# Expert preparation moved into the attention stage, and PE's attention program written out

## The chip, the cores and the metric

The kernel runs on one core of one Trainium2 chip. The metric is the device time of one execution in microseconds (us). Engines: PE (TensorE matmuls), PEld (its weight loads), DVE (VectorE), ACT (ScalarE), POOL (GpSimd) and SP (SyncE, which here only issues DMAs).

## The reference, cut to what matters

All values are float32. Input are two sets of 128 token sequences of length 128. Three stages follow one another:

```python
h = alignment(x, itok)                      # gradient of a soft Needleman-Wunsch score, [128, 128, 128]
h = h + attention(layernorm(h))             # 8 heads of 16, relative positions, T = D = 128
h = h + experts(layernorm(h))

# experts, per token:
normed = layernorm(x) * ln_g + ln_b         # x is itself already a layernorm of h
x_attn = normed @ attn_w.T + attn_b + x
hid = gelu(x_attn @ fc1_w[e].T + fc1_b[e])  # e by the token's place, not by its scores
y   = hid @ fc2_w[e].T + fc2_b[e]
out = gelu(y @ next_w.T + next_b)
```

The router's scores are computed in the reference but do not enter its result. `fc2` and `next` are both linear with nothing between them, so the kernel multiplies them once ("folds" them) and uses one matrix per expert.

## The kernel before, in words

There are three blocks of code, each with one program per engine. Between two blocks all engines meet at a barrier. Within a block the order of each engine's work is written by hand, and semaphores say what waits for what.

**Alignment** (lines 96 to 550) is left as it is, but for three small loads that are added to its list of constants.

**Attention** (lines 553 to 1250) goes over 16 groups of 8 sequences. `round_(g, s)` is one group on one engine, with eight steps b = 0 to 7, one per sequence. The work is deeply staggered: in step b, PE turns the centred scores of sequence b (`turn_s`), computes the content scores of sequence b + 2 and the position scores of b + 5 (`scores`), and multiplies the weights of b with the values (`weighted`). ACT copies the position scores out (`copy_f`), SP writes them to DRAM (`put_scores`) and reads them back shifted into the tile BD (`get_scores`). DVE adds BD to the content scores and takes the maximum (`add_scores`), POOL subtracts it (`centre`), ACT takes exponentials. Between these stand the pieces that prepare the next groups (norms, transposes, projections) and finish the last one (`turn_o`, `project`, `residual`). DVE's `residual` at L1181 produces the rows that are stored to `h2_dram`; POOL's `residual` at L759 runs once per group at b = 2. Where all 8 steps of a group are over, nothing stops: the stagger goes on into the next group.

`rounds` runs groups 0 and 1 as straight code, groups 2 to 11 in a loop of five passes over two groups each, and groups 12 to 15 again as straight code, on all five engines alike. In a loop the counts that the semaphores are compared with are computed from the loop's register.

At the start of attention DVE norms group 0 with POOL's help (`powers`); meanwhile PE has nothing to do, and runs two matmuls on the identity (L927) just ahead of its first real work. ACT then applies the norm (`apply_x`, L1002), PE turns the result (`turn_x`), and so on up to the first position scores (`position_alone`). I call this stretch the prologue.

**Experts** (lines 1254 to 1598) goes over 16 steps. Step k = 2e + s uses expert e and the rows of group e + 8s. For step 0 the block begins with all of this preparation, in a row: SP loads the rows (Hn), four small constants, the two halves of `fc2` (W2), then W1 and H3. PE multiplies W2 with nextT (`fold`, L1425), eight times, ACT copies each to WN (`keep`). DVE norms the rows, in two stages of moments and powers, to XF (normed once, L1555) and NN (normed twice, L1562); PE turns both (L1403), ACT copies them to XFT and NT (L1490), and PE multiplies NT with attnT (`project`, L1409). DVE then adds (`attended`) and also norms the rows of step 1 in full before it enters step 0. From `project(0)` on, the steps are a stream of matmuls.

The tiles of the three blocks share the memory: those of attention are given up before those of experts are made.

## Time and profile before

| | us |
|---|---|
| median of 3 runs | 1475.35 |
| lowest and highest | 1475.25, 1476.81 |
| the profiled execution | 1476.14 |
| its span, first to last instruction | 1474.2 |
| busy: PE, DVE, ACT, POOL | 1128.1, 1071.9, 758.6, 469.6 |
| mean granted TensorE clock | 0.910 |

The span is what the trace shows; the execution's time has 1.9 us more around it. A granted clock of 1.00 is 2.4 GHz, 0.50 is 1.2 GHz. All times below are counted from the span's start. Busy times overlap, since the engines work side by side; "idle before" is the time an engine stood still ahead of an instruction, with the work whose end released it.

### The profile page before, as it was taken

To read this page: it belongs to the slowest core of one execution; us is meant where nothing else is said; L and a number is where in the kernel's file an instruction comes from. 1 tells how busy PE (TensorE), PEld (TensorE's weight loads), DVE (VectorE), ACT (ScalarE), POOL (GpSimd) and SP (SyncE) were. 2 spreads that over 40 slices of the span, in tenths; PEclk is the share of its full clock that TensorE was granted. 3 is DMA by queue.
4 is the path that set the end of the run, shared out by engine and by line. 5 is a ranking of instruction groups with operands and counts; after the bars stand their busy time and mean duration, and the time that the engine had idled before them with its cause. 6 is when DMAs were issued, how large, how long until landed. Compare 5 with 4: busy or idle time off the path is not lost. (4 is left out here: it accounts for less than half of the span.)

```text
span 1474.2 us, 23574 instructions
## 1 busy us (share of the span) xinstructions
PE 1128.1 (77%) x7949; PEld 640.4 (43%) x7949; DVE 1071.9 (73%) x2678; ACT 758.6 (51%) x1122; POOL 469.6 (32%) x304
## 2 busy tenths in 40 slices
PE   5687888600002888888988889888896899999998
PEld 2333333200001455555555556555564544444443
DVE  4899999999994587778778877888764455554452
ACT  5433233300002677777777778777773444444443
POOL 0000000000002566666666676666643111111110
PEclk9999899955555799999999999999999899999999
DMA  4212111024423688888888988888884333333331
GB/s 118 61 58 93 79 58 58 0 86 171 171 114 99 190 242 258 245 244 247 245 238 255 263 251 245 244 255 258 233 241 157 134 115 114 114 113 101 99 109 49
DMA packets 211080, 236.78 MB, mean 161 GB/s; under 512 B 13005, under 2 KB 194765, under 8 KB 209485
## 3 DMA queue, kind: packets, MB, share of 16 engines
q1 hardware_dynamic: 211021, 236.02, 52.2%
q8 instruction: 33, 0.54, 0.2%
q14 instruction: 26, 0.21, 0.0%
HBM read 126.36 MB, written 105.43 MB: 157 GB/s over the span
## 5 line engine op out<-in xcount | busy, mean ns | idle before, releaser
L754 POOL TENSOR_TENSOR S<-S,mx 128x1024 f32<-128x1024 f32 x128 | 242.7, 1896 | 235.5 <-DVE mx L1167 235.5
L1163 DVE TENSOR_TENSOR S<-bank,BD 128x1024 f32<-128x1024 f32 x128 | 156.4, 1222 | 65.8 <-PE bank L853 62.5
L853 PE MATMUL bank<-KTm,QU 32*128 32x256 f32 x1024 | 183.1, 430 | 21.0 <-PE bank L853 20.7
L1038 ACT ACTIVATE FS<-bank 128x1024 f32<-128x1024 f32 x128 | 145.8, 1139 | 98.5 <-PE bank L853 97.0
L853 PE MATMUL bank<-Pm,QV 32*128 32x256 f32 x1024 | 185.2, 435 | 4.1 <-DVE S L1163 1.4
L1167 DVE TENSOR_REDUCE mx<-S 128x8 f32<-128x1024 f32 x128 | 156.2, 1220 | 4.4
L1044 ACT ACTIVATE PT<-bank 128x1024 f32<-128x1024 f32 x128 | 131.3, 1026 | 24.5 <-PE bank L905 21.0
L1520 ACT ACTIVATE HG<-bank,c 128x512 f32<-128x512 f32 x128 | 87.9, 686 | 105.8 <-PE bank L1416 102.5
L726 POOL MEMSET mhalf<- 128x8 f32 x1 | 0.1, 104 | 446.1 <-POOLq L186 446.1
L927 PE MATMUL bank<-ident 128*128 128x512 f32 x4 | 3.8, 1094 | 179.1 <-DVE powbase L1135 179.1
L905 PE MATMUL bank<-ident,S 128*128 128x128 f32 x1024 | 137.0, 277 | 3.1 <-POOL S L754 3.0
L1433 PE MATMUL bank<-HG,W2n 128*128 128x512 f32 x256 | 133.2, 612 | 0.0
L1384 POOL TENSOR_TENSOR rs<-pw,mhalf 128x8 f32<-128x8 f32 x32 | 53.0, 1658 | 249.9 <-DVE pw L1546 238.9
L905 PEld LDWEIGHTS bank<-ident,S 128*128 128x128 f32 x1024 | 114.8, 142 | 40.7 <-issue 40.7
L1416 PE MATMUL bank<-XA,W 128*128 128x512 f32 x256 | 125.7, 593 | 0.1
L853 PEld LDWEIGHTS bank<-KTm,QU 32*128 32x128 f32 x1024 | 79.0, 184 | 73.5 <-PE bank L853 73.0
L1569 DVE SCALAR_TENSOR_TENSOR XA<-bank,fcols,XFT 128x512 f32<-128x512 f32 x32 | 24.0, 751 | 104.2 <-PE bank L1409 102.4
L915 PE MATMUL bank<-PT,Vb 128*32 128x128 f32 x2048 | 82.5, 278 | 21.9 <-DVE On L1174 20.6
L853 PEld LDWEIGHTS bank<-Pm,QV 32*128 32x128 f32 x1024 | 79.9, 186 | 37.9 <-issue 26.0
L1148 DVE TENSOR_SCALAR Y<-Hx,mv,rs 128x128 f32<-128x128 f32 x128 | 48.8, 444 | 48.8 <-POOL rs L736 48.8
L1047 ACT ACT_TABLE_LOAD x1 | 1.3, 1283 | 153.4 <-PEq L186 153.4
L381 ACT ACTIVATE KK<-bank,neg2A 128x512 f32<-128x512 f32 x31 | 21.3, 688 | 114.3 <-PE bank L295 114.3
(191 smaller groups left out, 2347.2 us busy)
## 6 DMA issues: line engine op xcount, KB each, us to landing
f_dram<-FS SPq DMA_DIRECT2D x128, 516.0 KB, 4.5
BD<-f_dram SPq DMA_DIRECT2D x128, 512.0 KB, 5.3
kk_dram<-KK SPq DMA_DIRECT2D x6, 2056.0 KB, 6.3
KK<-kk_dram SPq DMA_DIRECT2D x6, 2056.0 KB, 9.2
h_dram<-late SPq DMA_DIRECT2D x16, 512.0 KB, 3.5
Hx<-h_dram SPq DMA_DIRECT2D x16, 512.0 KB, 6.1
Hr<-h_dram SPq DMA_DIRECT2D x16, 512.0 KB, 6.3
h_dram<-Hr SPq DMA_DIRECT2D x16, 512.0 KB, 6.9
```

What stands on the lines that cost most here:

```text
L754: pool.tensor_tensor(S[b % 4][:, :, :], S[b % 4][:, :, :], mx[:, b % 4, :].unsqueeze(2).to_broadcast([128, HEADS, N]), ALU.subtract).then_ ...
L853: return pe.matmul(bank[:, 2 * r * N:2 * (r + 1) * N], left[rows, :], right[rows, :, :], start=True, stop=True)
L905: last = pe.transpose(psum[2][:, h * N:(h + 1) * N], S[b % 4][:, h, :], ident[:, :])
L915: last = pe.matmul(sums_bank[c * VW:(c + 1) * VW, j * N:(j + 1) * N], Vb[s][:, b, 4 * j + c, :], PT[b % 2][:, 4 * j + c, :], start=True, s ...
L1038: act.activation(FS[b % 4][:, :, 1:N + 1, :].rearrange("p a c z -> p a z c"), psum[0][:, :].rearrange("p (a z c) -> p a z c", a=HEADS // 2 ...
L1044: act.activation(PT[b % 2][:, :, :], psum[2][:, :].rearrange("p (h n) -> p h n", h=HEADS), ACT.Exp, scale=DK ** -0.5).then_inc(s_pe, 1)
L1163: v.tensor_tensor(S[b % 4][:, :, :].rearrange("p (a z) k -> p a z k", z=2), psum[1][:, :].rearrange("p (a z k) -> p a z k", a=HEADS // 2, ...
L1167: v.tensor_reduce(mx[:, b % 4, :], S[b % 4][:, :, :], AX.X, ALU.max).then_inc(s_m, 1)
L1384: pool.tensor_tensor(rs3[:, c, :], pw3[:, c, :], mhalf3[:, :], ALU.pow).then_inc(s_po3, 1)
L1416: pe.matmul(psum[3][:, (c % 2) * 512:(c % 2) * 512 + 512], W1[s][:, c * 128:(c + 1) * 128], XA[s][:, half * 512:(half + 1) * 512], start=T ...
L1433: last = pe.matmul(psum[2][:, 0:512], W2n[s][:, c, :], HG[half][:, c, :], start=(c == 0), stop=(c == FC - 1))
L1520: act.activation(HG[half][:, c, :], psum[3][:, (c % 2) * 512:(c % 2) * 512 + 512], ACT.Gelu, bias=c1[s][:, c:c + 1]).then_inc(s_gl, 1)
```

## The change

1. Tiles and semaphores of the expert preparation are made before the attention block and live through both blocks (W2 lies in the memory of attention's score tiles S; H3 becomes attention's Hr). nextT, fcols and c2 are loaded with the constants of the alignment block.
2. At the start of attention, SP loads W2 ahead of the second Hx. PE does the eight folds and the small product for cn ahead of its first `turn_x`; its two identity matmuls are removed. ACT copies the folds, two at a time, ahead of its first `apply_x`.
3. In groups 13 to 15, SP loads attnT, the rows of groups 0 and 8, and the weights of both first steps. DVE and POOL norm group 0 in group 14, and the moments and powers of group 8 in group 15. PE turns XF and NN at steps 5 and 7 of group 15, ACT copies them at steps 6 and 7.
4. The attention block no longer waits for its last store; the expert block waits for it where it next needs a load of rows. The expert block begins with `project(0)`. DVE's only remaining preparation there is XF of step 1. The table for Gelu is loaded at the end of ACT's attention program.
5. PE's attention program goes over all 16 groups in straight code. The other engines keep `rounds` as it is.

```diff
+                    for part in range(2):
+                        sp.dma_start(W2[:, 4 * part:4 * part + 4, :],
+                                     t["fc2"][4 * part:4 * part + 4, :, :].rearrange("e d h -> d e h")).then_inc(s_w2[part], 16)
                     load(Hx[1], GB, s_hx[1])
...
+                            if isinstance(g, int) and g == NG - 3:
+                                if b == 4:
+                                    sp.dma_start(attnT[:, :], t["attnT"]).then_inc(s_c3, 16)
+                                if b == 6:
+                                    rows_again(0)
+                            if isinstance(g, int) and g == NG - 2:
+                                if b in (1, 2):
+                                    expert(b - 1)
+                                if b in (3, 4):
+                                    expert_folded(b - 3)
+                                if b == 6:
+                                    rows_again(1)
                             if b + AHEAD < GB or before(g, NG - 1):
                                 put_scores(*later(g, s, b + AHEAD))
...
                     sp.wait_ge(s_h2, NG * 2)
+                    sp.wait_ge(s_h2o, (NG - 1) * 16)
                     sp.dma_start(h2_dram[NG - 1, :, :], Hr[(NG - 1) % 2][:, :, :].rearrange("p b d -> p (b d)")).then_inc(s_h2o, 16)
-                    sp.wait_ge(s_h2o, NG * 16)
...
+                            if isinstance(g, int) and g == NG - 2 and b in (3, 5):
+                                powers_again((b - 3) // 2)
+                            if isinstance(g, int) and g == NG - 1 and b in (4, 6):
+                                powers_again(2 + (b - 4) // 2)
...
-                    pe.wait_ge(s_powin, 2)
-                    for _ in range(2):
-                        pe.matmul(psum[2][:, 0:512], ident[:, :], view(ident[:, :], 0, [[0, 4], [1, 128]]), start=True, stop=True)
+                    pe.wait_ge(s_c2, 16 * NC2)
+                    pe.matmul(psum[1][:, 0:EXPERTS], nextT[:, :], c2[:, :], start=True, stop=True).then_inc(s_cn, 1)
+                    for e in range(EXPERTS):
+                        fold(e)
                     turn_x(0, 0)
...
                             if b == 7:
                                 turn_o(g, 0)
+                            if g == NG - 1 and b == 5:
+                                turn_rows(0)
+                            if g == NG - 1 and b == 7:
+                                turn_rows(1)
...
-                    rounds(pe, round_)
+                    for g in range(NG):
+                        round_(g, g % 2)
...
+                    act.wait_ge(s_cn, 1)
+                    act.activation(cn[:, :], psum[1][:, 0:EXPERTS], ACT.Identity, bias=fcols[:, 3:4]).then_inc(s_cn, 1)
+                    for pair in range(EXPERTS // 2):
+                        keep(pair)
                     apply_x(0, 0)
...
                             if b == 7:
                                 copy_o(g, 0)
+                            if isinstance(g, int) and g == NG - 1 and b == 6:
+                                act.wait_ge(s_tp, 1)
+                                act.activation(XFT[:, :], psum[0][:, :], ACT.Copy).then_inc(s_ft, 1)
+                            if isinstance(g, int) and g == NG - 1 and b == 7:
+                                act.wait_ge(s_tp, 2)
+                                act.activation(NT[:, :], psum[1][:, :], ACT.Identity, scale=fcols[:, 0:1], bias=fcols[:, 1:2]).then_inc(s_ft, 1)
...
+                            if isinstance(g, int) and g == NG - 2:
+                                if b == 1:
+                                    moments_again(0)
+                                if b == 4:
+                                    second_norm(0)
+                                if b == 5:
+                                    rows_once()
+                                if b == 7:
+                                    rows_twice()
+                            if isinstance(g, int) and g == NG - 1:
+                                if b == 2:
+                                    moments_again(1)
+                                if b == 5:
+                                    second_norm(1)
...
-                    for s in range(2):
-                        weights(0, s)
-                        load(H3, 0, s, s_h3)
-                    sp.wait_ge(s_cn, 2)
-                    sp.wait_ge(s_wn, EXPERTS)
-                    for s in range(2):
-                        folded(0, s)
+                    load(H3, 0, 0, s_h3)
+                    sp.wait_ge(s_h2o, NG * 16)
+                    load(H3, 0, 1, s_h3)
...
-                    pe.wait_ge(s_c3, 16 * NC3)
-                    pe.matmul(psum[1][:, 0:EXPERTS], nextT[:, :], c2[:, :], start=True, stop=True).then_inc(s_cn, 1)
-                    for e in range(4):
-                        fold(e)
-                    turn(0, 0)
-                    for e in range(4, EXPERTS):
-                        fold(e)
-                    pe.wait_ge(s_cn, 2)
-                    turn(0, 1)
+                    pe.wait_ge(s_c3, 16)
                     project(0)
-                    pe.wait_ge(s_wn, EXPERTS)
```

`turn_rows(0)` is eight transposes of XF, `turn_rows(1)` eight of NN. `moments_again` is the statistics of 8 sequences, `second_norm` three small operations, `rows_once` and `rows_twice` the operations of L1555 and L1562, `powers_again` one power as at L1384. They do what the expert block's `turn`, `norm` and `norm_again` did for step 0.

## Rows read from the trace of the kernel before

**Rows 1.** Timeline, seam of attention and experts: start us, length us, engine, line, operation.
```profile
1133.45 1.16 PE L847 MATMUL bank<-woutT,OT 128*128 128x128 f32 x8 [0.69 <-ACT OT L1029]
1134.72 0.69 DVE L1181 TENSOR_TENSOR Hr<-bank,Hr 128x512 f32<-128x512 f32 x1 [2.73 <-PE bank L847]
1135.44 0.35 SPq L721 DMA_DIRECT2D h_dram<-Hr  x1
...
1154.16 3.88 PE L1425 MATMUL bank<-nextT,W 128*128 128x128 f32 x32
...
1160.21 1.98 PE L1409 MATMUL bank<-NT,attnT 128*128 128x512 f32 x4 [1.30 <-ACT NT L1490]
...
1173.20 0.69 DVE L1576 TENSOR_TENSOR H<-bank,H 128x512 f32<-128x512 f32 x1 [1.15 <-PE bank L1442]
```

**Rows 2.** Windows: stretch, its us, busy us of each engine, clock, DMA share, GB/s.
```profile
987.40:1027.30 39.90, 35.79 (x396) 23.59 (x396) 32.14 (x81) 30.85 (x47) 25.90 (x17) 1.00 0.87 253
...
1066.50:1105.00 38.50, 35.80 (x396) 23.09 (x392) 24.52 (x35) 29.11 (x43) 17.55 (x10) 1.00 0.83 242
...
1135.40:1160.20 24.80, 11.76 (x82) 11.36 (x82) 7.23 (x39) 8.45 (x12) 3.41 (x3) 0.72 0.62 221
```

**Rows 3.** Timeline, POOL: its `residual` in groups 2, 12 and 13.
```profile
590.34 2.37 POOL L759 TENSOR_TENSOR Hr<-Hr,bout 128x1024 f32<-128x1024 f32 x1
...
992.52 2.38 POOL L759 TENSOR_TENSOR Hr<-Hr,bout 128x1024 f32<-128x1024 f32 x1
...
1032.42 2.36 POOL L759 TENSOR_TENSOR Hr<-Hr,bout 128x1024 f32<-128x1024 f32 x1
```

**Rows 4.** The chain that ended last, seam: start us, length us, what.
```profile
1138.42 0.06 issue
...
1141.32 6.39 DMA W<-fc_in
```

**Rows 5.** Lines view, 1138 to 1160.3: count, busy us, mean ns, idle before.
```profile
L1555 DVE TENSOR_SCALAR XF<-Hn,mv,rs 128x128 f32<-128x128 f32 x8 | 2.1, 344 | 0.0
...
L1481 ACT ACT_TABLE_LOAD x1 | 1.3, 1283 | 5.1 <-PEq L666 5.1
L1490 ACT ACTIVATE NT<-bank,fcols 128x1024 f32<-128x1024 f32 x1 | 1.2, 1205 | 0.3 <-PE bank L1403 0.3
L1403 PE MATMUL bank<-ident,NN 128*128 128x128 f32 x8 | 1.0, 272 | 0.0
```

**Rows 6.** DMA view, code packets: 650 to 980, then 987.4 to 1130.
```profile
q14 instruction: 1, 0.01, 0.0%
...
q8 instruction: 12, 0.20, 0.6%
```

**Rows 7.** Timeline, start of attention.
```profile
453.36 0.38 SPq L671 DMA_DIRECT2D Hx<-h_dram  x1
...
465.32 3.75 PE L927 MATMUL bank<-ident 128*128 128x512 f32 x4 [179.11 <-DVE powbase L1135]
...
467.28 1.65 ACT L1002 ACTIVATE Xn<-Y,nb,rs 128x128 f32<-128x128 f32 x4 [16.91 <-POOL nb L742]
```

**Rows 8.** Windows, where PE's granted clock changes.
```profile
1134.60:1138.00 3.40, 0.01 (x1) 0.00 (x0) 0.69 (x1) 0.00 (x0) 0.00 (x0) 1.00 0.38 154
465.20:469.00 3.80, 3.68 (x5) 1.19 (x5) 2.25 (x11) 1.65 (x4) 1.85 (x2) 0.50 0.01 3
469.00:475.80 6.80, 4.13 (x20) 1.99 (x20) 2.29 (x13) 5.27 (x11) 0.00 (x0) 1.00 0.26 77
475.80:499.70 23.90, 21.61 (x81) 10.92 (x80) 12.07 (x40) 11.13 (x14) 10.76 (x9) 0.50 0.56 170
1147.70:1151.70 4.00, 3.95 (x18) 3.95 (x19) 2.43 (x11) 0.72 (x2) 3.13 (x2) 0.50 1.06 392
```

**Rows 9.** Timeline, DVE and ACT in group 15.
```profile
1110.42 1.23 DVE L1163 TENSOR_TENSOR S<-bank,BD 128x1024 f32<-128x1024 f32 x1 [1.57 <-DMA BD<-f_dram]
...
1129.43 0.38 ACT L1033 ACTIVATE OU<-bank 128x256 f32<-128x256 f32 x1 [0.28 <-PE bank L915]
```

More of the change, by code:

```diff
@@ L550, in _ @@
                         backward(step)
+        attnT = sb("attnT", [D, D])
+        WN = sb("WN", [128, EXPERTS, FF])
+        cn = sb("cn", [128, EXPERTS])
+        W1 = [sb(f"W1{s}", [D, FF]) for s in range(2)]
+        W2n = [sb(f"W2n{s}", [128, FC, D]) for s in range(2)]
+        c1 = [sb(f"c1{s}", [128, FC]) for s in range(2)]
+        cn2 = [sb(f"cn2{s}", [128, 1]) for s in range(2)]
+        Hn = [sb(f"Hn{s}", [128, GB, D]) for s in range(2)]
+        Hr = [sb(f"Hr{s}", [128, GB, D]) for s in range(2)]
+        XF = sb("XF", [128, GB, D])
+        NN = sb("NN", [128, GB, D])
+        XFT = sb("XFT", [D, GB * N])
+        NT = sb("NT", [D, GB * N])
+        XA = [sb(f"XA{s}", [D, GB * N]) for s in range(2)]
+        st3 = sb("st3", [128, GB, 6])
+        mv3 = sb("mv3", [128, GB, 2])
+        pw3 = sb("pw3", [128, 2, GB])
+        rs3 = sb("rs3", [128, 2, GB])
+        rr3 = sb("rr3", [128, 3, GB])
+        mhalf = sb("mhalf", [128, GB])
+        idle3 = sb("idle3", [128, 1])
+        s_c3 = sem("s_c3")
+        s_hn = [sem(f"s_hn{s}") for s in range(2)]
+        s_h3 = [sem(f"s_h3{s}") for s in range(2)]
+        s_w = [sem(f"s_w{s}") for s in range(2)]
+        s_v3 = sem("s_v3")
+        s_pi3 = sem("s_pi3")
+        s_po3 = sem("s_po3")
+        s_nf = sem("s_nf")
+        s_tp = sem("s_tp")
+        s_ft = sem("s_ft")
+        s_at = sem("s_at")
+        s_xa = sem("s_xa")
+        s_f1 = sem("s_f1")
+        s_gl = sem("s_gl")
+        s_y3 = sem("s_y3")
+        s_w2 = [sem(f"s_w2{part}") for part in range(2)]
+        s_fold = sem("s_fold")
+        s_wn = sem("s_wn")
+        s_cn = sem("s_cn")
+        s_gt = sem("s_gt")
+        s_nx = sem("s_nx")
+        s_r3 = sem("s_r3")
+        s_out = [sem(f"s_out{s}") for s in range(2)]
         with ExitStack() as p2:
@@ L558, in build @@
             Hx = [sb2(f"Hx{s}", [128, GB, D]) for s in range(2)]
-            Hr = [sb2(f"Hr{s}", [128, GB, D]) for s in range(2)]
             Y = sb2("Y", [128, GB, D])
@@ L1256, in sb3 @@
                 return p3.enter_context(nc.sbuf_tensor(name, shape, dt))
-            attnT = sb3("attnT", [D, D])
-            nextT = sb3("nextT", [D, D])
-            fcols = sb3("fcols", [128, 4])
-            W2 = sb3("W2", [D, EXPERTS, FF])
-            WN = sb3("WN", [128, EXPERTS, FF])
-            c2 = sb3("c2", [D, EXPERTS])
-            cn = sb3("cn", [128, EXPERTS])
-            W1 = [sb3(f"W1{s}", [D, FF]) for s in range(2)]
-            W2n = [sb3(f"W2n{s}", [128, FC, D]) for s in range(2)]
@@ L1267, in build @@
[L1267 to L1275 removed]
+            H3 = Hr
@@ L1417, in hidden @@
                                   XA[s][:, half * 512:(half + 1) * 512], start=True, stop=True).then_inc(s_f1, 1)
-                    def fold(e):
-                        pe.wait_ge(s_w2[e // 4], 16)
-                        if e >= 2:
-                            pe.wait_ge(s_wn, e - 1)
-                        for c in range(FC):
-                            last = pe.matmul(psum[2 + e % 2][:, c * D:(c + 1) * D], W2[:, e, c * 128:(c + 1) * 128], nextT[:, :],
-                                             start=True, stop=True)
-                        last.then_inc(s_fold, 1)
                     def second(k, s, half, c):
```

160 lines of the change are left out of this document (84 added, 76 removed).

## The prediction

> **What bounds the kernel now.** I read the page first, then the stretches, then the order of time at the two places where a stage ends. The kernel is three blocks, one after the other: alignment to about 449, attention to 1138.5, experts to the end. The engines' busy shares are means over all three, so they say nothing here. What counts is the seam: the last residual sum of attention starts at 1134.72 and takes 0.69, so ends at 1135.41, and the first matmul of the experts that uses tokens (L1409, `project(0)`) starts at 1160.21 [rows 1]. These 24.80 us hold 11.8 us of PE and 7.2 of DVE work [rows 2]: store of the last group, the barrier, 2 MB of `fc2`, eight folds, a norm, transposes, copies, in a row. Inside attention the rounds of groups 2 to 11, the loop, take 40.22 us each (590.34 to 992.52, ten groups) and the first of the straight code after it 39.90 [rows 3]. PE is busy 35.8 of these 39.9 us and DVE 32.1 [rows 2]: the groups are close to PE's pace. In the expert stage PE is the pace as well; the change leaves its steps alone.
>
> **The seam.** All that the first step needs is done before the barrier: W2, the folds, both norms, XFT, NT, W1, W2n. Left between the last residual and `project(0)`: SP issues the store (1135.44 to 1135.79) and no longer waits for it; then the barrier. The barrier's cost: by the chain the next block's first instruction started at 1138.48, and the wait for the store's landing, 3.0 us after its issue, filled nearly all the time before [rows 4]. I allow 0.4 from the end of SP's issue, so `project(0)` starts about 0.85 after the last residual. Gain 24.80 - 0.85 = 23.9. Ends: 24.3 (barrier 0.1 after the residual itself) and 20.9 (the block end drains the store after all, 3.0 us). The table load for Gelu goes ahead of the barrier, beside PE's last projection, and costs nothing; without that cover 1.3 [rows 5]. H3 for step 0 is loaded just after the barrier and is first read 13 us after `project(0)` starts (1173.20) [rows 1], so a load of 4 us is hidden; step 1's load waits for the last store and has a step more. XF of step 1, which remains in the new block, takes 2.1 [rows 5] on an otherwise idle DVE.
>
> **PE without a loop.** The rounds are the same; waits on constants take the place of waits on computed values. Ten of sixteen groups leave the loop. The step from loop to straight code is 40.22 - 39.90 = 0.32 a group [rows 3], but there all engines left the loop, here PE alone. PE is the one nearest to the pace, so I take 0.30 x 10 = 3.0. Ends: 0 (another engine's own register work holds the pace) and 3.3. The price of straight code is fetching: from 650 to 980 not one 16 KB code packet of queue 8 moves, from 987.4 to 1130 there are twelve, one per 12 us, and the groups there are the faster ones [rows 3, 6]. So about 28 more packets cost nothing on this evidence. The Trainium skill, "Runtime: NRT & Kernel Launch", section "Instruction fetch mechanics", says that code is streamed in 16 KiB blocks by the sequencer itself, mostly hidden, and that a taken branch to a target that isn't held forces a fetch before work goes on. The trace agrees with the first; for the second it shows no packet at PE's back edges, so by the page, too, the loop's stall is not here to be saved.
>
> **Start of attention: the folds.** They now stand on PE, and their copies on ACT, ahead of `apply_x(0,0)`, which runs at 467.28 [rows 7]. SP issues W2's two halves when the first Hx has landed, at 453.36, ahead of Hx[1] and Hr[0]; 2 MB at the 392 GB/s of [rows 8] is 5.3 us, and DVE reads Hx[1] only behind the prologue, so they aren't late. A 0.5 MB store took 3.0 us from issue to landing, 1.3 of them transfer at 392 GB/s; so 1 MB is 1.7 + 2.7 = 4.4, against 6.39 behind other loads [rows 4]: first half in at 457.8 to 459.8, I take 458.5. At the lower clock 18 matmul records took 3.95 us [rows 8]: a fold (8 records) 1.76; at the upper, 32 took 3.88 [rows 1]: 0.97. PE has been idle, its granted clock is 0.50 (1.2 GHz), and it rose to 1.00 (2.4 GHz) 3.7 us after work began (465.3 to 469.0) [rows 7, 8]. So 2.1 folds in 3.7 us, 5.9 x 0.97 = 5.7, end at 467.9; one more copy of 1024 columns (1.2, as that to NT) [rows 5]: ACT is free at 469.1, 1.8 late. With a clock that stays down all the way: 8 x 1.76 = 14.1, so 6.5 late. I take +2.4, nearer to the first. Then the clock behind it: before, two warm-up matmuls end as `turn_x(0,0)` starts, and the prologue has the upper clock from 469.0 to 475.8 [rows 8]. Now PE stands still for about 2.9 us while ACT copies and applies, and the prologue comes later against the same clock. What PE does between 469.0 and 475.8 is 4.1 us; at half speed all of it would be 4.1 more. I take +1.8. It can also gain: 475.8 to 499.7 runs at 0.50 with PE busy 21.6 of 23.9 us; should the clock stay up after the folds, up to 5 come back, the rest being held by ACT and DVE. Start together: **+4.2**, ends -3 and +10.
>
> **Group 14** (`NG - 2`). Added on DVE is what one such norm takes at the seam, 7.2 us [rows 2]: XF and NN 2.1 each [rows 5] at b = 5 and 7, and of the 3.0 left some 2.4 for the moments at b = 1; on POOL two powers, 3.3 together (POOL's busy time at the seam, 3.4). No group 16 is to be prepared, so it has room: DVE is busy 24.5 of 38.5 us there against 32.1 in group 12, 7.6 less [rows 2]. With the work back it is at most as slow as group 12: 39.9 - 38.5 = 1.4. I take +0.7. The loads (attnT, W1, W2n twice, Hn twice: 2 MB more in groups 13 and 14) stand on SP ahead of `put_scores` and `get_scores`; each costs SP about 0.4 us, which it has, but the DMA engines are busy 0.83 there [rows 2]. That shows at one place, below.
>
> **Group 15** sets the end of the block. Three terms. (a) At b = 2 the moments of group 8 (2.4) stand ahead of `add_scores(4)`, which begins at 1110.42 after 1.57 idle because BD lands only then [rows 9]. Free DVE at 1111.3, BD later by the 0.5 MB of Hn[1] ahead of it (1.3 us): +1.2, ends 0.3 and 2.5. (b) `turn_rows(0)` at b = 5: eight transposes, 1.0 [rows 5], ahead of `content_alone(7)`, so ahead of the last `add_scores`, `centre`, `turn_s`: each waits for the one before, +1.0 passes through. (c) At b = 7 `turn_rows(1)` stands ahead of the last `weighted`, and the copy to NT (1.2) [rows 5] ahead of the last `copy_sums` on ACT. `copy_sums` ran at 1129.43 after 0.28 idle [rows 9], with all behind it serial. The transposes end about as the exponentials and `copy_o` do, so the copy's 1.2 passes through: +1.2. The copy to XFT falls into ACT's wait at b = 6 and is free. Together **+3.4**, ends +1.5 and +5.5.
>
> **Clock at the seam.** PE stands still for about 1.7 us between its last matmul (ends 1134.61) and `project(0)` [rows 1]; before, the clock was still 1.00 up to 1138.0 with PE idle since 1134.61 [rows 8]. It probably holds; where not, some 4 us run at half speed. I take +0.5 (0 to 3.5).
>
> **Sum.** -23.9 - 3.0 + 4.2 + 0.7 + 3.4 + 0.5 = -18.1. The profiled execution took 1476.14 (span 1474.2 and 1.9 around it), so 1458.0 against its own; it lies 0.8 over the median of 1475.35. Against the median: **1457.3**.
>
> **Rivals.**
> (1) The folds meet a low clock and keep the prologue low: start +10 in place of +4.2, 1463.1. For it: the 24 us at 0.50 at this place with PE busy 21.6 of them [rows 8]; against: a solid run of PE work raised it in 3.7 us. 0.15.
> (2) PE's loop wasn't what made the 0.32: gain 0 for that edit, 1460.3. For it: DVE and ACT stay in their loop. 0.12.
> (3) The preparation isn't hidden in groups 13 to 15: BD is late at each of the last steps, 1.3 us on some five of them, 1463.8. For it: BD is already awaited once [rows 9]. 0.09.
> (4) Slower: the straight code starves PE. If it waits out each of the 28 more packets, at 1.1 us each (0.6% of 16 engines' 142.6 us, over twelve) [rows 6] that is +31 and outweighs the -18.1 + 3.0 = -15.1 of the rest: 1491. It decides from 0.54 us a packet. Against it: the groups with packets run 0.32 faster than those without. 0.03.
> (5) The block's end still waits for the store: 1460.3. 0.03.
> (6) The clock stays up from the folds on: start -3, 1450.1. 0.08.
> The forecast itself 0.50, its own range 1454 to 1461.
>
> The range 1450 to 1465 leaves out (4) and the ends of (1), (3) and (6). No change is what lies within 0.2%, 3 us: that or slower needs 15 us of errors with one sign, or (4): faster 0.96, same 0.01, slower 0.03.
>
> **What would show it.** The last residual sum to the first `project(0)` under 1.5 us; POOL's `residual` 39.9 to 40.0 apart in all groups, with 16 KB packets throughout; `apply_x(0,0)` at about 469.7 in place of 467.28; the last residual about 3 us later against the start of group 15; no instruction of the new norm on the chain in group 14. Wrong if the seam is over 4 us, if the groups still take 40.2, or if the start moves by more than 8.

## The result, and the profile after

The changed kernel takes 1466.22 us (median of 4 runs, 1462.23 to 1467.09), the kernel before 1476.01 beside it: ratio 0.9928, 95% interval 0.9909 to 0.9948. So it is 0.7% faster, 9.8 us, where 18 were forecast, and the time lies just outside the range of 1450 to 1465. The profiled execution took 1462.23 with a span of 1460.3. A second set of six runs of the same kernel gave 1465.15, against 1476.49 for the kernel before, 0.9926 (0.9909 to 0.9944), span 1462.7.

First the windows of the changed kernel, with the columns of [rows 2]: group 12, group 14, group 15 from its first division (`On<-bank,rd`) to its last, the seam, and `project(0)` up to the first Gelu.

```profile
986.46:1026.38 39.92, 35.80 (x396) 23.60 (x396) 32.13 (x80) 30.80 (x46) 25.93 (x17) 1.00 0.86 253
1065.50:1104.92 39.42, 35.39 (x396) 23.09 (x388) 33.27 (x72) 28.61 (x42) 20.83 (x12) 1.00 0.94 277
1104.92:1138.76 33.84, 26.75 (x266) 19.70 (x259) 21.49 (x47) 14.52 (x20) 16.74 (x9) 0.85 0.44 137
1144.10:1145.06 0.96, 0.00 (x1) 0.03 (x1) 0.00 (x0) 0.00 (x0) 0.00 (x0) 0.50 0.14 55
1145.06:1149.90 4.84, 4.84 (x7) 2.15 (x8) 1.80 (x4) 0.00 (x0) 0.00 (x0) 0.60 0.96 322
```

And of the kernel before the two stretches that answer to the third and the fifth (its seam is in [rows 2]), then its groups 2 to 11 as a whole.

```profile
1105.02:1130.58 25.56, 20.55 (x242) 14.35 (x243) 16.04 (x25) 11.86 (x17) 13.63 (x7) 1.00 0.57 176
1160.21:1163.47 3.26, 3.18 (x7) 1.35 (x8) 1.98 (x5) 0.00 (x0) 0.00 (x0) 1.00 0.68 195
...
585.28:987.56 402.28, 361.15 (x3924) 235.71 (x3928) 321.89 (x790) 308.06 (x460) 258.89 (x161) 1.00 0.85 249
```

The seam is what was forecast: under 1 us where there were 24.80. Group 15 is not: 33.84 us against 25.56, with DVE 5.45 us busier, PE 6.2 us busier and the granted clock at a mean of 0.85. Expert work starts at a clock of 0.60, and its first stretch takes 4.84 us in place of 3.26. The straight code of PE changed nothing: groups 2 to 11 of the changed kernel, from 584.18 to 986.46, take the same 402.28 us.

Group 15 and the seam in order of time, changed kernel (start us, length us, engine, line, operation, idle before).

```profile
1110.63 2.37 POOL L841 TENSOR_TENSOR Hr<-Hr,bout 128x1024 f32<-128x1024 f32 x1
...
1110.83 0.54 DVE L1335 BATCH_NORM_AGGREGATE mv<-st 128x2 f32<-128x6 f32 x7
...
1111.40 1.62 DVE L1337 TENSOR_SCALAR pw<-mv 128x8 f32<-128x8 f32 x1
...
1112.94 1.21 DVE L1299 TENSOR_TENSOR S_all<-bank,BD 128x1024 f32<-128x1024 f32 x1
...
1114.21 2.02 PE L944 MATMUL bank<-KTm,QU 32*128 32x256 f32 x8 [2.10 <-DVE S_all L1299]
...
1125.67 1.90 POOL L836 TENSOR_TENSOR S_all<-S_all,mx 128x1024 f32<-128x1024 f32 x1 [3.35 <-DVE mx L1303]
...
1125.95 1.64 DVE L1341 TENSOR_TENSOR rr<-mv,rs 128x8 f32<-128x8 f32 x1
1127.63 0.17 DVE L1342 TENSOR_TENSOR rr<-rr,rs 128x8 f32<-128x8 f32 x1
...
1131.00 0.64 PE L1006 MATMUL bank<-PT,Vb 128*32 128x128 f32 x16 [2.00 <-DVE On L1310]
1132.54 1.94 PE L996 MATMUL bank<-ident,S_all 128*128 128x128 f32 x8 [0.89 <-POOL S_all L836]
...
1143.39 0.69 DVE L1317 TENSOR_TENSOR Hr<-bank,Hr 128x512 f32<-128x512 f32 x1 [3.22 <-PE bank L938]
1144.11 0.35 SPq L804 DMA_DIRECT2D h_dram<-Hr  x1
...
1145.06 3.75 PE L1528 MATMUL bank<-NT,attnT 128*128 128x512 f32 x4 [1.77 <-PEq L716]
...
1149.90 1.49 ACT L1604 ACTIVATE HG<-bank,c 128x512 f32<-128x512 f32 x2 [7.02 <-PE bank L1535]
```

Three things are to be seen. (1) `pw<-mv`, the last small operation of `moments_again`, on 128x8 numbers, takes 1.62 us and ends at 1113.02, as POOL's residual sum ends at 1113.00; `rr<-mv,rs`, the first of `second_norm`, takes 1.64 and ends at 1127.59, as POOL's `centre` ends at 1127.57; the like instruction behind it takes 0.17. So DVE's moments stand in step 2 not for 2.4 us but from 1109.06 to 1113.02. (2) PE has a hole (idle time between two of its instructions) of 2.10 us ahead of the matmuls that wait for the `add_scores` behind `pw`, and one of 2.00 at the end of step 6. (3) About where each hole is the granted clock falls to 0.50, as the windows between its changes show (same columns):

```profile
1114.80:1121.60 6.80, 6.42 (x42) 4.98 (x40) 3.46 (x5) 1.41 (x2) 4.67 (x3) 0.50 0.43 141
1121.60:1131.90 10.30, 7.85 (x92) 5.34 (x92) 8.63 (x14) 3.93 (x6) 4.03 (x3) 1.00 0.14 53
1131.90:1135.30 3.40, 2.76 (x13) 2.79 (x14) 0.32 (x2) 0.97 (x2) 2.09 (x2) 0.50 0.00 0
1135.30:1142.10 6.80, 4.17 (x45) 3.34 (x44) 1.36 (x4) 3.42 (x6) 0.00 (x0) 1.00 0.01 2
1142.10:1149.00 6.90, 5.13 (x12) 2.69 (x11) 1.59 (x3) 0.78 (x1) 0.00 (x0) 0.51 0.57 193
```

The whole span by marks of the two profiled executions (the kernel before, then the changed one; us):

| stretch | before | after | difference | forecast |
|---|---|---|---|---|
| start of span to start of the attention block | 449.08 | 447.14 | -1.9 | 0 |
| to the first division of group 0 | 55.93 | 56.53 | +0.6 | +4.2 |
| to that of group 14 | 561.56 | 561.83 | +0.3 | -3.0 |
| to that of group 15 | 38.45 | 39.42 | +1.0 | +0.7 |
| to the end of the last residual | 30.39 | 39.16 | +8.8 | +3.4 |
| to `project(0)` | 24.80 | 0.98 | -23.8 | -23.9 |
| to the first Gelu | 3.26 | 4.84 | +1.6 | +0.5 |
| to the end | 310.78 | 310.43 | -0.3 | 0 |

The first row is spread of the alignment block, in which the change adds only three small loads: in the second profile of the same kernel it took 449.05. "Last residual" is DVE's last sum of the attention block. Without it the two traces differ by -12.0, near the medians' -11.3 of the larger set.

### The profile page after: what moved, and what is told of

Same layout as the page of the kernel before. It is cut to its first block and busy times, and to the rows that moved or that the text cites. A ratio compares the mean times of both kernels' runs of the same rounds, so it can differ in the third digit from the quotient of the medians.

```text
span 1460.3 us, 23361 instructions
## 1 busy us (share of the span) xinstructions
PE 1126.5 (77%) x7945; PEld 642.7 (44%) x7945; DVE 1075.5 (74%) x2678; ACT 758.2 (52%) x1118; POOL 469.7 (32%) x303
## 5 line engine op out<-in xcount | busy, mean ns | idle before, releaser
L836 POOL TENSOR_TENSOR S_all<-S_all,mx 128x1024 f32<-128x1024 f32 x128 | 242.9, 1898 | 236.8 <-DVE mx L1303 236.8
L944 PE MATMUL bank<-KTm,QU 32*128 32x256 f32 x1024 | 182.6, 429 | 23.0 <-PE bank L944 20.6
L1299 DVE TENSOR_TENSOR S_all<-bank,BD 128x1024 f32<-128x1024 f32 x128 | 156.3, 1221 | 56.6 <-PE bank L944 54.9
L1303 DVE TENSOR_REDUCE mx<-S_all 128x8 f32<-128x1024 f32 x128 | 156.2, 1220 | 4.4
L996 PE MATMUL bank<-ident,S_all 128*128 128x128 f32 x1024 | 137.9, 278 | 3.8 <-POOL S_all L836 3.6
L996 PEld LDWEIGHTS bank<-ident,S_all 128*128 128x128 f32 x1024 | 115.4, 142 | 41.7 <-issue 41.2
L1506 POOL TENSOR_TENSOR rs<-pw,mhalf 128x8 f32<-128x8 f32 x28 | 46.4, 1656 | 247.2 <-DVE pw L1630 237.7
```

The costliest lines, as they stand in the source:

```text
L836: pool.tensor_tensor(S[b % 4][:, :, :], S[b % 4][:, :, :], mx[:, b % 4, :].unsqueeze(2).to_broadcast([128, HEADS, N]), ALU.subtract).then_ ...
L944: return pe.matmul(bank[:, 2 * r * N:2 * (r + 1) * N], left[rows, :], right[rows, :, :], start=True, stop=True)
L996: last = pe.transpose(psum[2][:, h * N:(h + 1) * N], S[b % 4][:, h, :], ident[:, :])
L1299: v.tensor_tensor(S[b % 4][:, :, :].rearrange("p (a z) k -> p a z k", z=2), psum[1][:, :].rearrange("p (a z k) -> p a z k", a=HEADS // 2, ...
L1303: v.tensor_reduce(mx[:, b % 4, :], S[b % 4][:, :, :], AX.X, ALU.max).then_inc(s_m, 1)
L1506: pool.tensor_tensor(rs3[:, c, :], pw3[:, c, :], mhalf[:, :], ALU.pow).then_inc(s_po3, 1)
```

## The experiments

All were timed in turns with the kernel before, on the same chip within a set. The first eight were run in two sets, in which the kernel before had 1476.49 and 1476.4; the last four against 1475.47 and 1476.18. "Changed kernel" is 1465.15, of the first.

**The changed kernel again.**

> The changed kernel once more, unaltered, to have its own spread and a second trace. The first trace (span 1460.3) has the alignment block 1.9 us shorter than before; the other three executions were 3.5 to 4.9 us longer than the profiled one. Theory A (the extra is in the blocks the change touches, the clock in group 15 falling at another place): the alignment block ends within 0.5 us of 447.1 and group 15's On(0) to On(7) differs from 33.8 by several us. Theory B (the extra is the alignment block, which differs from one execution to the next whatever the change): alignment ends 1.5 to 3 us later and the rest is the same within 1 us.

Measured: 1465.15, 0.9926 (0.9909 to 0.9944). The alignment block ended 1.9 us later (Theory B). Group 15 took 33.72 us, the seam 0.98, `project(0)` to Gelu 4.91, and the clock changed at the same places from the block's start on, within 1 us: the stretches repeat in a second execution.

**PE's attention program back in its loop.**

```
-                    for g in range(NG):
-                        round_(g, g % 2)
+                    rounds(pe, round_)
```

> The changed kernel with PE's attention program back in the loop; everything else as changed. In the trace of the changed kernel, groups 1 to 11 still take 40.2 us each. Theory 1 (writing out PE alone gives nothing, the pace per loop group is held by the register work of the other engines): the same time within 1 us, groups 40.2. Theory 2 (PE's straight code did save 3 us, and something else took it): 3 us slower, groups about 40.5.

Measured: 1506.09, 1.0201 (1.0181 to 1.0221), 41 us slower than the changed kernel; every theory missed. Groups 2 to 11 took 448.28 us instead of 402.28. PE's waits from 600 to 1100, and queue 8 in the same stretch:

```profile
PE bank L996 <- issue: 33.9, 8, 4.9
...
q8 instruction: 47, 0.77, 0.6%
```

Eight stalls of "issue" on PE, two at each of the four back edges, 33.9 us together; behind them the clock fell to 0.50 each time (663.5, 755.7, 847.9, 940.0). (A back edge is the jump from the loop's end to its start; five passes have four.) The kernel before has 14 code packets there, this one 47: 33 more, eight for each pass. Straight code has one per 12 us and a pass takes 80, so that is about all the code of a pass, fetched again each time. Both loops hold the same rounds. What differs is what stands ahead and behind: the folds' instructions are new ahead of it, so the loop begins at another place of PE's program.

**The same loop, 190 instructions further on.** Waits that are already satisfied, at the end of PE's alignment program:

```
+                    for _ in range(190):
+                        pe.wait_ge(s_const, 16 * NCONST)
```

> The changed kernel with PE's attention program in the loop (1506.09 us), and 190 waits on an already reached count put at the end of PE's alignment program, where PE has nothing to do for 150 us. They only move the loop by 190 instructions against the 256-instruction blocks in which PE's code is fetched. In the trace of the looped kernel one pass is some 1730 instructions, a block is fetched about 30 instructions ahead of each back edge, and after it PE stands still twice for about 4.2 us while two blocks are fetched again. In the kernel before, the last fetch lies some 200 instructions ahead of the first back edge and none follows. Theory 1 (place of the loop against the fetched blocks decides whether it is held): no code packets during the passes, groups at 40.2, 1465 us within 2. Theory 2 (something else of the changed kernel starves the loop, such as the folds ahead of it or the code that follows it): stays at 1504 to 1508.

Measured: 1466.66, 0.9939 (0.9924 to 0.9954). The stalls are gone:

```profile
586.04:988.39 402.35, 361.23 (x3924) 235.74 (x3928) 321.82 (x790) 308.22 (x460) 259.07 (x161) 1.00 0.84 249
...
q8 instruction: 15, 0.25, 0.2%
```

So 190 more instructions make the program 39 us faster (1506.09 to 1466.66, each beside a kernel before of 1476.4 to 1476.5). The place of the loop decides, not the folds.

**The kernel before with 120 such waits.**

> The kernel before with 120 such waits at the same idle place, nothing else changed. Theory 1 (place): the back edge now comes some 60 instructions behind a block's fetch, the first block is dropped, each of the four passes that follow costs some 9 to 11 us: 1476 + 41 = 1517, between 1510 and 1520. Theory 2: 1476 within 2, the waits themselves being hidden.

Measured: 1487.88, 1.0082 (1.0062 to 1.0102). The loop of the kernel before can be made slow too, by instructions that do nothing, but at under a third of the price: groups 2 to 11 took 415.23 us, 13.0 more, where the loop above took 46.0 more, and both theories missed the time (1510 to 1520, or 1476). PE stalled twice, 4.9 and 5.0 us (before 741.13 and 908.71), at every second back edge, with 31 packets in the stretch. Why two of four back edges are slow isn't settled by this.

**All five engines without a loop in attention.**

```
-                body(0, 0)
-                body(1, 1)
-                with eng.Fori(1, NG // 2 - 2) as it:
-                    body(it * 2, 0)
-                    body(it * 2 + 1, 1)
-                for g in range(NG - 4, NG):
+                for g in range(NG):
```

> The changed kernel with the attention programs of all five engines written out for 16 groups. Theory 1 (some other engine's loop costs the 0.32 us a group): groups 2 to 11 at 39.9, 3.2 us faster. Theory 2 (the difference of groups 12 and 13 comes from there being less work ahead, not from the loop): groups stay at 40.2, same time.

Measured: 1463.71, 0.9914 (0.9898 to 0.9931), and groups 2 to 11:

```profile
588.28:987.31 399.03, 357.80 (x3924) 235.89 (x3924) 321.08 (x791) 308.12 (x460) 259.13 (x161) 1.00 0.87 252
```

3.25 us fewer, 0.32 a group: the very difference of [rows 3], which PE alone did not bring. With PE written out, it is in the loops of the other engines. The median shows only 1.4 of it. In this trace the attention block's first part (to `apply_x(0,0)`) took 20.94 us instead of 19.19, but that is not the edit's doing: it took 20.91 and 21.11 in two other kernels that leave it alone (see the start of attention below). Why the medians differ by less than 3.25 isn't shown.

**DVE's second preparation at steps 6 and 7 of group 15.**

```
-                                if b == 2:
+                                if b == 6:
                                     moments_again(1)
-                                if b == 5:
+                                if b == 7:
                                     second_norm(1)
```

(POOL's two powers of group 15 go from steps 4 and 6 to 6 and 7.)

> The changed kernel with the norm of step 1 moved inside group 15: moments from step 2 to step 6 on DVE, the three small operations from step 5 to step 7, POOL's two powers to steps 6 and 7, where DVE stood idle 4.1 and 3.0 us. Theory 1 (these operations ahead of add_scores(4) and add_scores(7), each with one small operation held until POOL's running operation ended, cost some 2.2 and 1.3 us, and the 2.1 us hole they leave on PE let the clock fall from 1114.8 to 1121.6, worth about 2): group 15 from On(0) to On(7) falls from 33.8 to about 28.5, total 5 us faster. Theory 2 (the transposes and copies at steps 5 to 7 are what costs, the norm is a small part): at most 2 us faster.

Measured: 1457.62, 0.9880 (0.9861 to 0.9899), 7.5 us faster than the changed kernel. Group 15, and `project(0)` to Gelu:

```profile
1108.56:1136.02 27.46, 22.59 (x266) 16.14 (x259) 18.81 (x47) 14.42 (x20) 16.82 (x9) 1.00 0.54 170
1141.83:1145.05 3.22, 3.14 (x7) 1.32 (x8) 1.98 (x5) 0.00 (x0) 0.00 (x0) 1.00 1.05 324
```

Of the 8.3 that group 15 had lost, 6.4 come back with the same instructions, PE needs 4.2 us less for the same 266 matmul records, and the clock stays at 1.00 over the seam. Neither small operation is held now: `pw<-mv` and `rr<-mv,rs` take 0.17 each, with POOL idle beside them. The transposes, the copies and Hn[1]'s load are all still there, and 1.9 us of the 8.3 with them.

**Two identity matmuls in each hole of group 15.**

```
+                            if g == NG - 1 and b in (3, 6):
+                                (wait for the bank's last reader)
+                                for _ in range(2):
+                                    pe.matmul(psum[b // 6][:, 0:512], ident, (ident x4), start=True, stop=True)
```

> The changed kernel with two matmuls on the identity at steps 3 and 6 of group 15, in the 2.1 and 2.0 us in which PE waits for DVE (some 1.9 us of work each, results not used). Theory 1 (the half clock from 1114.8 to 1121.6 and from 1131.9 to 1135.3 follows from these holes and costs 2 to 4 us): the clock stays at 1.00 through group 15, On(0) to On(7) falls from 33.8 to about 31, total 2 to 3 us faster. Theory 2 (the clock's part is small against the waits themselves): within 1 us.

Measured: 1462.78, 0.9909 (0.9896 to 0.9923). Group 15:

```profile
1104.57:1135.12 30.55, 26.24 (x274) 17.46 (x267) 21.38 (x47) 14.39 (x20) 16.74 (x9) 1.00 0.48 149
```

With more work on PE the group is 3.3 us shorter, and its clock is 1.00. So about 3.3 of the 8.3 were half clock. The holds stayed (1.62 and 1.64 us, DVE busy 21.4). The fall at the seam stayed too, at 1138.6 for 6.8 us.

**POOL's residual sum of group 15 at step 3.**

```
-                            if b == 2:
+                            if b == (3 if isinstance(g, int) and g == NG - 1 else 2):
                                 residual(g, s)
```

> The changed kernel with POOL's operation on Hr in group 15 one step later (step 3 in place of 2), so that it doesn't run beside DVE's small operation pw<-mv, which takes 1.62 us in the changed kernel and 0.17 where POOL is idle. Theory 1 (a small DVE operation is held until POOL's running operation ends, and this hold is part of the 2.1 us hole): pw takes 0.17, add_scores(4) starts 1.4 earlier, total 1.4 to 3 us faster, the more if the clock then holds. Theory 2 (the 1.62 has another cause, such as the moments just ahead of it): pw stays at 1.6 and the time is the same.

Measured: 1463.66, 0.9908 (0.9895 to 0.9922). On DVE, and the group:

```profile
1113.74 0.17 DVE L1337 TENSOR_SCALAR pw<-mv 128x8 f32<-128x8 f32 x1
...
1107.27:1140.39 33.12, 27.01 (x266) 20.17 (x259) 19.97 (x47) 14.50 (x20) 16.70 (x9) 0.85 0.44 138
```

The hold was POOL's residual: without it beside it `pw` takes 0.17 again. But the group got only 0.7 shorter. The hole of 2.10 us on PE is now one of 0.69, with others of 0.29 and 0.89 behind it, and still the clock fell, at 1118.7 for 3.4 us and at 1132.3 for 6.8: 10.2 us at half clock together, as in the changed kernel (6.8 and 3.4). The hold of `rr` beside `centre` stayed (1.64), and PE's second hole with it (1.98). So the hold of `pw` alone isn't the loss, and a hole of 2 us isn't needed for the clock's first fall. Nor does the length of a hole decide: the kernel with DVE's work at steps 6 and 7 has holes of 0.89, 1.30 and 1.00 us on PE in this group, and its clock stayed at 1.00.

**PE's turns and ACT's NT copy behind the last users.**

```
                             weighted(g, s, b)
+                            if g == NG - 1 and b == 5:
+                                turn_rows(0)
+                            if g == NG - 1 and b == 7:
+                                turn_rows(1)
...
                     copy_sums(NG - 1, GB - 1)
+                    (the activation that copies to NT)
                     copy_o(NG - 1, 1)
```

> The changed kernel with the same work in group 15, but PE turns the prepared rows behind weighted(15,5) and weighted(15,7) instead of ahead of them, and ACT copies the second of them (NT) behind copy_sums(15,7) instead of ahead of it. Theory 1, as the forecast had it (terms of 1.0 and 1.2 us): these three instructions stand in the steps' chain, since PE turns rows (1.04 us each) ahead of the weighted sums and ACT's NT copy (1.21 us) ahead of the last copy of sums, so the last residual comes 2 to 3 us earlier (group 15 from On(0) to On(7) 33.8 -> 32, and 1.2 us behind it) and the median falls from 1465 to about 1462.5. Theory 2: the first of the two PE turns (1124.72 to 1125.76) lies beside the wait for DVE's held rr and costs nothing, and only the NT copy is in the chain: -1.2 us, 1464. Theory 3: PE's turns filled holes; without them there the clock falls longer and nothing is won: 1465 or more.

Measured: 1463.52, 0.9919 (0.9906 to 0.9932). Group 15, and `project(0)` to Gelu:

```profile
1106.90:1139.76 32.86, 26.77 (x266) 19.71 (x259) 21.48 (x47) 13.89 (x20) 16.72 (x9) 0.84 0.44 138
1145.56:1148.79 3.23, 3.15 (x7) 1.33 (x8) 1.99 (x5) 0.00 (x1) 0.00 (x0) 1.00 1.03 327
```

1.0 less in the group (33.84 and 33.72 in the changed kernel's two profiles, 33.56 in that of the next experiment, which leaves the group alone) and 0.5 behind it: last division to the end of the last residual 4.83 us instead of 5.32. The 0.5 is not the NT copy. It is also 4.83 in the profiles of three kernels in which turns and copy stand as in the changed one (PE in its loop, the same 190 instructions further on, and no loop on any engine), and all three kept the clock at 1.00 over the seam, as this one did. So the clock's fall at the seam comes and goes without an edit of PE's work there, and that late turns prevented it here isn't shown. The medians differ by 1.6.

**Identity matmuls over the seam:** one behind `project(15, 0)`, two behind `project(15, 1)`.

```
                     project(NG - 1, 0)
+                    pe.matmul(psum[2][:, 0:512], ident, (ident x4), start=True, stop=True)
                     turn_o(NG - 1, 1)
                     project(NG - 1, 1)
+                    (twice the same)
```

> The changed kernel with three more matmuls of 512 columns on the identity (results unused): one behind project(15,0), two behind project(15,1), where PE waits for the last residual and the block's end. Theory 1: the half clock from 1142.1 to 1149.0 in the changed kernel comes from PE's holes at the end of attention, and it makes the first projection of the expert stage 3.75 us instead of 1.96 and the way from the projection to the first Gelu 4.8 instead of 3.3 us; with the holes filled the clock holds at 1.00 over the seam and the median falls by 1.5 us, 1465 -> 1463.5. Theory 2: the fall is started by the earlier hole in group 15 (1129 to 1131), so the clock still falls and nothing changes (or +0.5 for the matmul ahead of turn_o(15,1)).

Measured: 1462.35, 0.9913 (0.9900 to 0.9926). `project(0)`, and the stretch to Gelu:

```profile
1145.50 1.95 PE L1531 MATMUL bank<-NT,attnT 128*128 128x512 f32 x4 [0.45 <-PEq L716]
...
1145.50:1148.72 3.22, 3.14 (x7) 1.32 (x8) 1.98 (x5) 0.00 (x0) 0.00 (x0) 1.00 0.96 284
```

Group 15 kept its falls (1115.3 and 1132.4), the third is gone. Against the changed kernel's trace that is worth 1.6 us behind `project(0)` and 0.5 ahead of the last residual's end, less 0.4: the seam took 1.37 us instead of 0.98, as PE works on the added matmuls to 0.45 us before `project(0)`. That PE's holes at the end of attention set this fall isn't shown. With PE's work and holes there unchanged in kind, five profiles have it (the changed kernel twice, holes filled, POOL's sum at step 3, and the one below) and four have not (the two with PE's loop, the one without any loop, and DVE's work at steps 6 and 7).

**Identity matmuls between the last fold and `turn_x(0, 0)`.**

```
                         fold(e)
+                    for _ in range(2):
+                        pe.matmul(psum[1][:, 0:512], ident, (ident x4), start=True, stop=True)
                     turn_x(0, 0)
```

> The changed kernel with two matmuls of 512 columns on the identity (results unused) between the last fold and the first turn of x, where PE stood idle for 2.65 us while ACT did apply_x. Theory 1: the half clock from 469.7 to 493.6 comes from PE's idle time in the start of attention; with this hole filled it starts later, the work from turn_x(0,0) to the first On loses 1 to 2 us, and the median falls by as much. Theory 2: the clock falls anyway, because the holes behind (0.9, 0.4, 0.7 us and those beside DVE's preparation) stand: no change within 0.5 us. Theory 3: the clock falls earlier or later by a shift alone, and the time changes by less than can be measured.

Measured: 1465.54, 0.9927 (0.9913 to 0.9941): no gain. The clock fell at 471.9, 23.6 us after the block's start, where it fell 22.6 after it in the changed kernel, and came back only at 502.6:

```profile
471.90:502.60 30.70, 27.20 (x99) 13.38 (x101) 14.38 (x51) 15.06 (x23) 11.43 (x9) 0.50 0.46 138
```

30.7 us at half clock in place of 23.9. The kernel with DVE's work at steps 6 and 7, whose start isn't touched, shows the same late return (502.2) and the same 2 us more to the first division, so this is not the matmuls' doing. How long the clock stays low there varies between profiles, 23.9 or 30.7 us, and the 7 us more cost 2. The kernel before varies as well: with 120 waits, which stand far ahead of this stretch, it was low for 17.1 us instead of 23.9 and took 35.94 us from `apply_x(0,0)` to the first division instead of 37.73.

**What the experiments point to, in one kernel:** the edits of four of them together (DVE's preparation late, PE's turns and NT copy late, identity matmuls over the seam, no loop on any engine).

> What the experiments point to, together: the changed kernel with (1) DVE's second preparation in group 15 at steps 6 and 7 instead of 2 and 5 (alone: -7.5 us), (2) PE's turns of the prepared rows behind weighted(15,5) and weighted(15,7) and ACT's NT copy behind the last copy of sums (alone: -2), (3) three identity matmuls over the seam (alone: -1.6 in the trace) and (4) all five engines' attention programs without a loop (alone: -3.3 in groups 2 to 11, given back in part at the start). If all four add up, with (2) and (3) counted once for the seam's clock and (1) taking part of (2): 1465 - 7.5 - 1 - 0.5 - 2 = 1454, faster than both kernels. Rival: (1) already takes all that group 15 and the seam had lost, and (4) is given back in the start of attention: 1457 to 1458, the same as with (1) alone.

Measured: 1453.16 us (1452.42 to 1454.06), 0.9844 (0.9829 to 0.9860) of the kernel before, 1.6% and 23 us faster: faster than both, and 12 us under the changed kernel. That is the 1454 of the sum, not the 1457 to 1458 of the rival: no run of it took over 1454.06.

```profile
586.13:985.12 398.99, 357.87 (x3924) 236.10 (x3924) 321.18 (x790) 307.88 (x460) 258.94 (x161) 1.00 0.86 252
1103.56:1131.16 27.60, 24.17 (x266) 17.73 (x259) 18.91 (x47) 13.70 (x20) 16.01 (x9) 0.94 0.53 164
1137.36:1140.59 3.23, 3.15 (x7) 1.32 (x8) 1.99 (x5) 0.01 (x1) 0.00 (x0) 1.00 0.88 283
```

The groups' 3.3, group 15's 6.2, 0.5 in the last residual and 1.6 behind `project(0)`, less 0.4 for the matmuls in the seam (1.37 us), add up to 11.2, close to what was measured. Two of the edits show no gain here. Group 15 took 27.46 with DVE's work late alone, so the late turns and NT copy brought nothing on top (the clock fell for 3.4 us at 1113.7 in this trace). And that kernel kept the clock over the seam at 0.98 us without the added matmuls, so they probably cost 0.4. Neither was left out in a run of its own.

## Why the prediction was wrong

**The seam** was right: 0.98 us against 0.85, and PE's first instruction waits for nothing but the block's change (`PEq L716`). The rivals with a store awaited or the starving of PE did not come: the packets of the straight code cost nothing (groups at 40.2 in both).

**Group 15 is the step that failed:** +8.8 to the last residual, forecast +3.4 with a top of 5.5. By the runs:

- Term (a), "the moments of group 8 (2.4) stand ahead of `add_scores(4)`": it was put at +1.2, ends 0.3 and 2.5, from DVE free at 1111.3 and BD 1.3 later, and four things were not in it. `pw` was held until POOL's residual ended (1.45 more; shown by moving that residual). The three small operations of step 5 stand in no term, though they are on DVE ahead of the last `add_scores`: 2.0 us, of which `rr`'s hold until `centre` ended is 1.47 (by the end times; in no run is `centre` itself moved). With DVE late in two steps PE stood idle more, up to 2.1 us at once. And the clock fell: 3.3 us (shown by filling the holes). Moving DVE's work away gave back 6.4, so that is what the work of term (a) and of step 5 cost where it stood, in place of 1.2. Nor was BD late: it landed at 1110.76, 2.2 us before `add_scores(4)`, which started as DVE came free; I had priced the load that didn't matter.
- The prediction asked for the clock at the seam and at the start, but took group 15 as 1.00 throughout, because it was 1.00 there before. PE was busy only 20.6 of 25.6 us there, against 35.8 of 39.9 in group 12, and new waits came on top. I had no term for that.
- Terms (b) and (c), 2.2 together, are open. Moving those instructions behind the last users gave 1.0 with DVE's work early and nothing with it late (27.60 against 27.46). With DVE's work late and the clock at 1.00 group 15 is still 1.9 us longer than before, but no run splits that.
- The two holds could have been read from the kernel before, by the same kind of operation in the lines from 820 to 1130 (count | busy us, mean ns | idle before):

```profile
L1133 DVE TENSOR_SCALAR powbase<-mv 128x8 f32<-128x8 f32 x6 | 3.1, 509 | 0.2
L1135 DVE TENSOR_SCALAR powbase<-mv 128x8 f32<-128x8 f32 x6 | 0.9, 158 | 0.0
```

  The first takes 0.51 us, as it begins beside POOL's `centre` and ends 0.02 to 0.03 us behind it; the second takes 0.16. That is a hold of 0.35 us in each group, and I did not weigh it. "SBUF — State Buffer" of the Trainium skill, section "SBUF: two separate sides", says that VectorE and GpSimd share a pair of ports as an exclusive lock: a DVE operation in a two-port mode, or one with two SBUF inputs beside a GpSimd operation that reads SBUF, waits until the running GpSimd one is over. This trace agrees: `rr` has two SBUF inputs, `pw` goes from SBUF to SBUF, POOL's operations read SBUF, and both end 0.02 us behind POOL's. That `pw` runs in a two-port mode is seen in no view.

**PE without a loop** was forecast at -3.0 and gave 0. That was rival (2), with its reason: the 0.32 a group is in the other engines' loops, as writing all five out showed (-3.25). The step that failed is "PE is the one nearest to the pace, so I take 0.30 x 10": it is nearest by busy time, but that is no reason that its own loop sets the pace. Which of the other four engines' loops does was not tried. The edit was not without worth, however. With the folds ahead of it PE's loop would have stood at a place where it costs 41 us; straight code has no such place. Against the kernel before this can't be seen, and no view of its trace could show it. The Trainium skill ("Runtime: NRT & Kernel Launch", section "Instruction fetch mechanics") says that a taken branch whose target isn't in the current two-page window forces a fetch. I had read from it that there was nothing to save; the run with the loop agrees with it, at 8 stalls of 4.2 us each on average. The kernel before and the one with 190 more instructions don't agree with the window of two pages: a pass of theirs is some seven packets of code, and it runs without a stall and without a packet of queue 8 from 651 to 980.

**The start of attention** was forecast at +4.2 and gave +0.6. W2's first half was in 9.4 us after the block's start, as forecast. The folds took 8.75 us instead of 9.4 and the last copy 1.02 instead of 1.2, and `apply_x(0,0)` came 1.0 later than before (19.19 against 18.20 from the block's start), not 2.4. This is one execution. In the twelve profiles with the folds it lies at 19.0 to 19.7 in nine and at 20.9 to 21.1 in three, in which the clock rose 3.4 us later and the folds took 10.2 to 10.4 us. The +1.8 for the clock behind it did not come: counted from the block's start the clock fell 4.2 us earlier but also rose 4.2 earlier (469.7 to 493.6, against 475.8 to 499.7, 23.9 us both), and from `apply_x(0,0)` to the first division it took 37.34 us against 37.73. The forecast counted only the fall. From the block's start to the first division the twelve took 56.4 to 59.2 us, and the kernel before 55.93 (54.11 in the profile with 120 waits): 0.5 to 3.2 more than 55.93, so +4.2 was too high in all, and +0.6 is near the low end.

**Group 14**: +1.0 against +0.7; DVE's busy time rose by 8.75 us (24.52 to 33.27), above group 12's 32.13, yet the group (39.42) isn't longer than group 12 (39.92).

**Clock at the seam**: +1.6 against +0.5, within its ends; 0.5 more of it lies ahead of the last residual's end, in the +8.8. It fell there in five of the nine profiles in which PE's end of attention was not edited, and what decides it is open.

So the sum missed by 6.1 against the trace: +5.4 in group 15, +3.3 for PE's loop with the groups to 14, +1.1 at the seam's clock and +0.3 in group 14, less 3.6 at the start and 0.3 at the end. The first two have one sign. The forecast had them in separate rivals, the second as (2) at 0.12, the first, through BD, as (3) at 0.09; together they passed the range's top, although the start gave 3.6 back. That was luck, an error of the other sign. The seam, the largest term, was right by its mechanism.

## What to carry to other kernels

Work that is hidden beside others is best put where its engine's delay lets nobody wait: the same instructions cost 6.4 us more at steps 2 and 5 of the last group than at 6 and 7. In a stretch where TensorE already waits (here it was busy 20.6 of 25.6 us), price a new wait twice, once as time and once as half clock behind it (3.3 of 8.3 us here). When instructions are added ahead of a loop on TensorE, look at the code packets of each pass afterwards: 190 instructions moved the same loop by 39 us.

## What the runs showed of the hardware that was not expected

- A loop of unchanged content costs TensorE one or two stalls of 3.8 to 5.0 us at a back edge, or none, by its place in the program alone: 1466.66 with 190 instructions more ahead of it, 1506.09 without them; the kernel before, 1476.4, becomes 1487.88 with 120 more. Queue 8 tells: 14 or 15 packets in 500 us when the loop is held, 31 or 47 when not.
- An operation of DVE on 8 columns took 1.62 and 1.64 us in place of 0.17 while POOL ran one of 2.37 and of 1.90. BATCH_NORM_AGGREGATE on DVE, beside the same one of 2.37, took its usual 0.15 and was not held.
- In group 15 the clock fell for 10.2 us in all, behind holes of 2.0 to 2.1 us on PE, and also where the first hole was 0.69; with more PE work in the holes it didn't fall, and the group was 3.3 us shorter. It didn't fall either beside holes of 0.89 to 1.30 us, with DVE's work late.
- At the start of attention the clock came back at 493.4 to 496.3 in ten profiled executions with the folds and at 502.2 and 502.6 in two others, without an edit that explains it. At the seam it fell in some profiles and not in others in the same way. What decides it stays open.
